# Expert units of a mixture-of-experts layer: another order of TensorE's blocks, and a shorter split of the folded masks that VectorE does later

## The chip, the cores and the metric

One core of a Trainium2 chip runs the whole program. The metric is the device time of one execution in microseconds (us). Besides the time of the program there is a profile of one execution: which instruction ran when on TensorE (PE for matmuls, PEld for its weight loads), VectorE (DVE), ScalarE (ACT), GpSimd (POOL), and when SyncE (SP) issued DMAs.

## The reference

The layer is a cross attention with a residual, followed by a mixture of experts on the normalized result, with a residual too. The change touches only the experts. Cut to them:

```
x  = hidden_states                      # 2048 tokens x 256
w_dense = top-6 of softmax(x @ gate_weight.T) over 64 slots
flat = w_dense[:, inv_mapping]          # 8 experts x 8 slots
scalar = flat.sum(-1); soft = softmax(flat, empty slots masked)
for each expert f, with w = soft[:, f]:
    xe   = x + w @ mask_up_W.T                      # "masks"
    gate = silu(fused(xe, gate_W, gate_qa, gate_qb, gate_scale, w))
    up   =      fused(xe, up_W,   up_qa,   up_qb,   up_scale,   w)
    out += scalar[:, f] * fused(gate * up, down_W, down_qa, down_qb, down_scale, w)
fused(x, W, qa, qb, s, w) = x @ W.T + s * sum_k w_k (x @ qa_k.T) @ qb_k.T   # rank 8
out += shared expert (silu(x@Wg)*(x@Wu))@Wd
```

The intermediate width of an expert is 176, that of the shared expert 352.

## The kernel before, in words

Attention fills the first half of the run. Then come the router and the shared expert, and from about 588 us the routed experts. Their work is cut into 32 **units**: 8 experts times 4 chunks of 512 tokens, unit n being chunk n mod 4 of expert n div 4. Everything is kept transposed, features in the partitions, tokens in the free dimension.

Each engine has its own list of instructions, written by hand, and semaphores between them. On TensorE the blocks of a unit n are:

- `base(n)` (L1617), 18 matmuls: gate, up and the packed rest of both from x. Weights and x are split in a high and a low part (fp32r), so each product takes three matmuls per half of the features.
- `base_masks(n)` (L1633), 3 bf16 matmuls: the mask term. `w @ mask_up_W.T` is folded through the expert's weights: `WM = mask_up_W x W1` (`fold`, L1600, once for each expert, into PSUM bank `OUT_A`), so the mask term is WM times the slot weights WT.
- `low_in(n)` (L1608, L1609), 7 matmuls into bank `OUT_A`: x times the low-rank input factors.
- `mix(n)` (L1640 to L1642): the weighted low-rank product `aw` times QB, added to gate and up. L1640 and L1641 use half of the rows each and run side by side.
- `low_down(n)` (L1648): hidden values times the low-rank down factors, into `OUT_A`.
- `down(n, half)` (L1659), two halves of 4 fp32 matmuls each (8 passes in the trace).

VectorE has `weigh_low(n)` (L1920: `aw` from `OUT_A`), `hidden(n)` (L1924, L1927: up times the silu that ScalarE made, L1792), `weigh_down(n)` (L1934: reads `OUT_A` of low_down), `add(n, half)` (L1945: into x1), and once for each expert `read_fold` (L1899: the folded masks out of `OUT_A`), `high_w1` (L1895: high part of the next expert's weights) and `split_fold` (L1904 to L1910). The last one turns the fp32 folded masks, held six times over in 48 rows (six products of three bf16 parts of the masks with three parts of the slot weights), into bf16: each row keeps the part that its term needs. GpSimd takes the low part of the next weights (`low_w1`, L1485) as soon as `high_w1` is done, then scales QB (L1491) and DW (L1493) for the expert after (from the third expert on). SP issues all loads; those of the next expert's W1 wait for `low_w1`.

`OUT_A` is a single bank that low_in, low_down and fold share in turn, so each must wait until VectorE has read what was there before: `dw_done` (weigh_down), `aw_done` (weigh_low), `wm_read` (read_fold). TensorE works two units ahead: gate and up of unit n+2 are made while unit n is brought down. The loop over units before is, on TensorE:

```
mix(n+1); low_down(n); base(n+2); base_masks(n+2); [fold(next expert)]; down(n,0); low_in(n+2); down(n,1)
```

and on VectorE:

```
hidden(n+1); weigh_down(n); [read_fold]; add(n,0); weigh_low(n+2); add(n,1); [high_w1; split_fold]
```

where the blocks in brackets come in the first unit of each expert but the last. A first fold and split (expert 0) stand ahead, between the last blocks of the shared expert, whose `sh_hidden` (L1884) on VectorE comes behind the split and whose down product (L1590) waits for it.

Of the kernel before, what the change touches and what calls it, by code (L numbers as in the profile page):

```python
# [1307 lines left out]
def ffn(nc, g, out):  # L1308
# [3 lines left out]
    with ExitStack() as ctx:  # L1312
        def sb(n, s, d=F32):
            return ctx.enter_context(nc.sbuf_tensor(n, s, d))
# [14 lines left out]
        WB = [sb(f"WB_{j}", [P, TOK]) for j in range(2)]  # L1329
        WT = [sb(f"WT_{j}", [P, TOK], BF16) for j in range(2)]  # L1330
        WM = [sb(f"WM_{j}", [P, W1C], BF16) for j in range(2)]
        mu_w, part, terms = sb("mu_w", [P, W1C]), sb("part", [P, W1C], BF16), sb("terms", [P, 3])
        aw = sb("aw", [P, CH])
        sg, hh = sb("sg", [P, 2, 2, CH]), sb("hh", [P, 2, 2, CH])
        SHW = sb("SHW", [P, 2, 2 * PADDED])
# [44 lines left out]
        with nc.Block() as block:  # L1380
# [136 lines left out]
            def _(pe):  # L1517
# [79 lines left out]
                def fold(f):  # L1597
                    pe.wait_ge(w1_in, 32 * (f + 1))
                    for k in range(2):
                        ins = pe.matmul(bank(OUT_A), MU[:, k, :], W1[:, k, :], start=(k == 0), stop=(k == 1))  # L1600
                    ins.then_inc(wm_full, 1)

                def low_in(n):
                    f = n // NCH
                    j, cols = f % 2, cols_of(n)
                    for t, (w, x) in enumerate(((W1hi[j], xhi), (W1hi[j], xlo), (W1lo[j], xhi))):
                        for k in range(2):
                            pe.matmul(bank(OUT_A), w[:, k, 3 * P:4 * P], x[:, k, cols], start=(t + k == 0), stop=False)  # L1608
                    pe.matmul(bank(OUT_A), WM[j][:, 3 * P:4 * P], WT[j][:, cols], start=False, stop=True  # L1609
                              ).then_inc(a_full, 1)  # L1610
# [9 lines left out]
                def masks_ready(n):  # L1620
                    f = n // NCH
                    if n % NCH == 0:
                        pe.wait_ge(wm_done, f + 1)
                        if f:
                            pe.wait_ge(wt_in[f % 2], 48 * ((f + 1) // 2))
                    if n < NCH and n % 2 == 0:
                        pe.wait_ge(wt_half[n // 2], 48)

                def base_masks(n):
                    j, cols = n // NCH % 2, cols_of(n)  # L1630
                    masks_ready(n)
                    for i in range(3):
                        pe.matmul(out_bank(n, i), WM[j][:, i * P:(i + 1) * P], WT[j][:, cols], start=False, stop=False)  # L1633

                def mix(n):
                    j = n // NCH % 2
                    if n % NCH == 0:
                        pe.wait_ge(scaled, 2 * (n // NCH) + 2)
                    pe.wait_ge(aw_done, n + 1)
                    pe.matmul(out_bank(n, 0), QB[j][0:64, 0:P], aw[0:64, :], start=False, stop=True)  # L1640
                    pe.matmul(out_bank(n, 1), QB[j][64:P, 0:P], aw[64:P, :], start=False, stop=True)  # L1641
                    pe.matmul(out_bank(n, 2), QB[j][:, P:2 * P], aw[:], start=False, stop=True).then_inc(g_full, 1)  # L1642

                def low_down(n):
                    pe.wait_ge(h_done, 2 * n + 2)
                    for k in range(2):
                        for s in range(2):
                            ins = pe.matmul(bank(OUT_A)[64 * s:64 * s + 64, 0:D], DA[n // NCH % 2][:, k, :],  # L1648
                                            hh[:, n % 2, k, s * D:(s + 1) * D], start=(k == 0), stop=(k == 1))
                    ins.then_inc(d_full, 1)  # L1650

                def down(n, half):
                    if 2 * n + half:
                        pe.wait_ge(y_done, 2 * n + half)
                    else:
                        pe.wait_ge(sh_added, 2 * NCH)
                    for i in (2 * half, 2 * half + 1):
                        for k in range(2):
                            ins = pe.matmul(bank(OUT_Y)[:, (i % 2) * D:(i % 2 + 1) * D], hh[:, n % 2, k, i * P:(i + 1) * P],  # L1659
                                            DW[n // NCH % 2][:, k, :], start=(k == 0), stop=(k == 1))  # L1660
                    ins.then_inc(y_full, 1)
# [34 lines left out]
                pe.wait_ge(p0_done[0], 1)  # L1696
                base(1)
                pe.wait_ge(wm_read, 1)
                masks_ready(0)
                low_in(0)  # L1700
                base_masks(0)
                base_masks(1)
                mix(0)
                low_in(1)
                for n in range(UNITS):
                    if n + 1 < UNITS:
                        mix(n + 1)
                    low_down(n)
                    if n + 2 < UNITS:
                        if (n + 2) % NCH == 0:  # L1710
                            pe.wait_ge(w1lo_done, (n + 2) // NCH + 1)
                        base(n + 2)
                        base_masks(n + 2)
                    pe.wait_ge(dw_done, n + 1)
                    if n % NCH == 0 and n // NCH + 1 < EXPERTS:
                        fold(n // NCH + 1)
                    down(n, 0)
                    if n % NCH == 0 and n // NCH + 1 < EXPERTS:
                        pe.wait_ge(wm_read, n // NCH + 2)
                    if n + 2 < UNITS:  # L1720
                        low_in(n + 2)
                    down(n, 1)

            @block.scalar
            def _(act):
# [71 lines left out]
            def _(dve):  # L1797
# [103 lines left out]
                def split_fold(f):  # L1901
                    j = f % 2
                    dve.wait_ge(wm_read, f + 1)
                    c.link(dve.tensor_copy(part[:], mu_w[:]))  # L1904
                    c.did(dve.tensor_scalar(WM[j][:], part[:], terms[:, 0:1], None, ALU.mult))  # L1905
                    c.link(dve.tensor_tensor(mu_w[:], mu_w[:], part[:], ALU.subtract))  # L1906
                    c.link(dve.tensor_copy(part[:], mu_w[:]))
                    c.link(dve.tensor_tensor(mu_w[:], mu_w[:], part[:], ALU.subtract))
                    c.link(dve.scalar_tensor_tensor(WM[j][:], part[:], terms[:, 1:2], WM[j][:], ALU.mult, ALU.add))
                    dve.scalar_tensor_tensor(WM[j][:], mu_w[:], terms[:, 2:3], WM[j][:], ALU.mult, ALU.add  # L1910
                                             ).then_inc(wm_done, 1)

                def weigh_low(n):
# [8 lines left out]
                def hidden(n):  # L1922
                    dve.wait_ge(sg_done, 2 * n + 1)
                    dve.tensor_tensor(hh[:, n % 2, 0, :], bank(3 * (n % 2) + 1), sg[:, n % 2, 0, :], ALU.mult  # L1924
                                      ).then_inc(h_done, 1)
                    dve.wait_ge(sg_done, 2 * n + 2)
                    dve.tensor_tensor(hh[0:I2, n % 2, 1, :], bank(3 * (n % 2) + 2)[64:64 + I2, :],  # L1927
                                      sg[64:64 + I2, n % 2, 1, :], ALU.mult).then_inc(h_done, 1)

                def weigh_down(n):  # L1930
                    dve.wait_ge(d_full, n + 1)
                    t0 = n % NCH * CH
                    for s in range(2):
                        ins = dve.tensor_tensor(hh[64:P, n % 2, 1, s * D:(s + 1) * D], bank(OUT_A)[64 * s:64 * s + 64, 0:D],  # L1934
                                                WB[n // NCH % 2][64 * s:64 * s + 64, t0 + s * D:t0 + (s + 1) * D], ALU.mult)
                    ins.then_inc(dw_done, 1)
# [51 lines left out]
                sh_hidden(11)  # L1988
                sh_add(3)
                weigh_low(0)  # L1990
                dve.wait_ge(g_full, 1)
                weigh_low(1)
                hidden(0)
                for n in range(UNITS):
                    if n + 1 < UNITS:
                        hidden(n + 1)
                    weigh_down(n)
                    fresh = n % NCH == 0 and n // NCH + 1 < EXPERTS
                    if fresh:
                        read_fold(n // NCH + 1)  # L2000
                    add(n, 0)
                    if n + 2 < UNITS:
                        weigh_low(n + 2)
                    add(n, 1)
                    if fresh:
                        high_w1(n // NCH + 1)
                        split_fold(n // NCH + 1)


def everything(nc, g, ctx):  # L2010
# [118 lines left out]
def lay_out(i):  # L2129
# [49 lines left out]
    w1[:, :, 2 * P:2 * P + I2], w1[:, :, 2 * P + 64:2 * P + 64 + I2] = gT[:, :, P:], uT[:, :, P:]  # L2179
    w1[:, :, 3 * P:3 * P + 64], w1[:, :, 3 * P + 64:] = qa("gate_qa"), qa("up_qa")  # L2180
    o["w1T"] = halves(w1)
    mu, rows = z(EXPERTS, D, P), z(P, 3)
    for t, (a, _) in enumerate(TERMS):
        mu[:, :, t * SLOTS:(t + 1) * SLOTS] = f(E + "mask_up_W")
        rows[t * SLOTS:(t + 1) * SLOTS, a] = 1
    o["muP"], o["term_rows"] = halves(mu), rows
    qb = lambda n: f(E + n).transpose(0, 1, 3, 2).reshape(EXPERTS, E_ALL, -1)
    q = z(EXPERTS, P, 2 * P)
# [35 lines left out]
```

## Time and profile before

| what | us |
|---|---|
| three runs | 1061.71, 1066.97 (median), 1068.05 |
| the profiled execution's own time | 1061.74 |
| its span in the profile | 1060.0 |
| TensorE busy with matmuls | 906.4 (86% of the span) |
| VectorE busy | 582.0 (55%) |
| ScalarE busy | 317.6 (30%) |
| GpSimd busy | 127.3 (12%) |

The span leaves out 1.7 us at the ends of the execution. Matmuls are pipelined: a matmul's record is longer than the distance to the next one's start, so durations on TensorE are read here as the distance between starts. "Idle before" is the time in which an engine had nothing running before an instruction, with the instruction that released it behind the arrow. The granted clock is the share of TensorE's full clock (2.4 GHz) that it was given in a stretch.

### The profile page before, as it was taken

Reading aid. Unit: us, or ns where it says so; the run is one execution under the profiler, and the core shown is the slowest. Engines: PE = TensorE matmul, PEld = TensorE weight load, DVE = VectorE, ACT = ScalarE, POOL = GpSimd, SP = SyncE. Lnnn points to the kernel's source line nnn. Section 1 sums busy time; section 2 is a strip of 40 time slices with the busy share of each in tenths; the row PEclk is TensorE's granted clock in tenths of the full one; section 3 lists DMA queues with packets and bytes.
Section 4 is the critical chain, followed back from the end, with each engine's and each line's share of the span. In section 5 each row is a group of like instructions: output and inputs, shape, how many; then the busy total and the mean of one; then the engine's idle time right before and its main releaser. Section 6 shows DMA issues by size and latency. Waiting matters only on the chain.

```text
span 1060.0 us, 13220 instructions
## 1 busy us (share of the span) xinstructions
PE 906.4 (86%) x5229; PEld 587.1 (55%) x5260; DVE 582.0 (55%) x1281; ACT 317.6 (30%) x546; POOL 127.3 (12%) x113
## 2 busy tenths in 40 slices
PE   1457989898989897772998999899898989898996
PEld 1134555555555555451686656566566656565664
DVE  1267685868586867653984253535435363535333
ACT  0114666565666665561351000000000000000000
POOL 1031130302030202002531000101001010101000
PEclk9968999998999998997699999999999999999999
DMA  4300000000000000003004210303021211202001
GB/s 152 103 22 25 2 25 1 27 1 26 1 26 1 1 1 1 1 1 107 19 6 101 63 33 3 87 8 89 8 65 33 60 38 30 67 3 63 1 20 59
DMA packets 20059, 36.62 MB, mean 35 GB/s; under 512 B 3560, under 2 KB 14056, under 8 KB 18968
## 3 DMA queue, kind: packets, MB, share of 16 engines
q1 hardware_dynamic: 19848, 34.67, 12.2%
q10 hardware_dynamic: 144, 1.05, 0.3%
q8 instruction: 43, 0.70, 0.3%
q14 instruction: 24, 0.20, 0.1%
HBM read 32.30 MB, written 3.41 MB: 34 GB/s over the span
## 4 chain that ended last, share of the span: by engine, by line
PE 41%; DVE 10%; issue 2%; ACT 1%; POOL 0%; DVEq 0%; ACTq 0%
PE psum L1659 11%; PE psum L1617 10%; PE psum L1608 4%; PE psum L1642 2%; PE psum L1640 2%; PE psum L1575 2%; PE psum L1648 2%; PE psum L1590 2%; DVE WM L1905 2%; PE psum L1633 1%; PE psum L1600 1%; DVE mu_w L1906 1%; DVE x L1945 1%; DVE hh L1934 1%; PE psum L1609 1%
## 5 line engine op out<-in xcount | busy, mean ns | idle before, releaser
L1077 ACT ACTIVATE s_PT<-psum 128x1024 f32<-128x1024 f32 x128 | 131.6, 1028 | 97.6 <-PE psum L923 96.1
L1659 PE MATMUL psum<-DW,hh 128*128 128x256 f32 x512 | 127.9, 395 | 23.1 <-DVE hh L1934 21.2
L1792 ACT ACTIVATE sg<-psum 128x512 f32<-128x512 f32 x32 | 19.1, 598 | 424.3 <-PE psum L1642 424.3
L1945 DVE SCALAR_TENSOR_TENSOR x<-psum,sums,x 128x256 f32<-128x256 f32 x128 | 56.1, 480 | 142.9 <-PE psum L1659 142.9
L1659 PEld LDWEIGHTS psum<-DW,hh 128*128 128x128 f32 x512 | 100.4, 198 | 46.0 <-DVE hh L1934 25.5
L1238 DVE TENSOR_REDUCE s_mx<-psum 128x2 f32<-128x514 f32 x128 | 88.3, 690 | 54.0 <-PE psum L937 53.7
L937 PE MATMUL psum<-s_KT,s_QX 49*128 49x512 f32 x256 | 65.8, 511 | 41.2 <-DVE s_mx L1239 41.2
L1239 DVE TENSOR_REDUCE s_mx<-psum 128x2 f32<-128x510 f32 x128 | 86.9, 679 | 0.0
L1013 PE MATMUL psum<-s_PT,s_Vx 128*17 128x256 f32 x1280 | 81.4, 403 | 1.1 <-ACT s_PT L1077 1.1
L992 PE MATMUL psum<-wkv,s_ctxT 128*128 128x512 f32 x160 | 77.4, 617 | 1.0 <-ACT s_Vx L1104 0.8
L937 PEld LDWEIGHTS psum<-s_KT,s_QX 49*128 49x128 f32 x256 | 24.5, 188 | 90.8 <-DVE s_mx L1239 56.4
L1485 POOL TENSOR_TENSOR W1lo<-W,W1hi 128x1024 fp32r<-128x1024 f32 x8 | 19.3, 2410 | 380.8 <-DVE W1hi L1895 380.8
L1617 PE MATMUL psum<-xhi,W1hi 128*128 128x512 f32 x192 | 62.8, 408 | 0.0
L1617 PE MATMUL psum<-xlo,W1hi 128*128 128x512 f32 x192 | 59.4, 390 | 0.0
L1617 PE MATMUL psum<-xhi,W1lo 128*128 128x512 f32 x192 | 59.3, 390 | 0.0
L923 PE MATMUL psum<-s_QX,s_KT 53*128 53x256 f32 x512 | 54.6, 292 | 3.9 <-ACT s_PT L1077 3.8
L1013 PEld LDWEIGHTS psum<-s_PT,s_Vx 128*17 128x17 f32 x1280 | 35.9, 102 | 36.4 <-issue 12.2
L923 PEld LDWEIGHTS psum<-s_QX,s_KT 53*128 53x128 f32 x512 | 48.8, 193 | 12.7 <-ACT s_PT L1077 5.0
L1924 DVE TENSOR_TENSOR hh<-psum,sg 128x512 f32<-128x512 f32 x32 | 22.1, 690 | 44.6 <-ACT sg L1792 44.6
L961 PE MATMUL psum<-idf,s_Ktok 128*128 128x128 f32 x256 | 42.6, 291 | 3.7 <-POOL s_Ktok L899 3.7
L992 PEld LDWEIGHTS psum<-wkv,s_ctxT 128*128 128x128 f32 x160 | 29.0, 196 | 29.2 <-issue 25.0
L952 PE MATMUL psum<-idf,s_Qtok 128*128 128x128 f32 x256 | 43.3, 293 | 0.0
(196 smaller groups left out, 1457.5 us busy)
## 6 DMA issues: line engine op xcount, KB each, us to landing
WB<-w_dram SPq DMA_DIRECT2D x14, 512.0 KB
s_ctxT<-in_ctxT SPq DMA_DIRECT2D x8, 640.0 KB, 4.1
W<-in_w1T SPq DMA_DIRECT2D x8, 512.0 KB, 3.5
DW<-in_downT SPq DMA_DIRECT2D x8, 256.0 KB, 9.7
out<-x SPq DMA_DIRECT2D x4, 512.0 KB, 2.9
x<-in_x SPq DMA_DIRECT2D x1, 1792.0 KB, 10.7
wkv<-in_wkvT ACTq DMA_DIRECT2D x1, 1024.0 KB
MU<-in_muP SPq DMA_DIRECT2D x8, 128.0 KB, 3.7
```

The costliest lines, as they stand in the source:

```text
L923: ins = pe.matmul(bank(2 + a)[:, kk * SQ:(kk + 1) * SQ], KT[BLOCK * a:BLOCK * a + S_ROWS, hp, k * P:(k + 1) * P], QX2[BLOCK * a:BLOCK * a ...
L937: ins = pe.matmul(bank(a), QX1[BLOCK * a:BLOCK * a + M_ROWS, hp, qt * P:(qt + 1) * P], KT[BLOCK * a:BLOCK * a + M_ROWS, hp, :], start=True ...
L952: ins = pe.transpose(o[:, i * SQ + qt * P:i * SQ + (qt + 1) * P], Qtok[b % 2][:, qt, 2 * hp:2 * hp + 2, :].rearrange("p h e -> p (h e)"), ...
L961: ins = pe.transpose(o[:, k * P:(k + 1) * P], Ktok[b % 2][:, k, 2 * hp:2 * hp + 2, :].rearrange("p h e -> p (h e)"), idf[:])
L992: ins = pe.matmul(o, ctxT[b % 2][:, s, kk, :], g["wkv"][:, w, kk, :], start=(n == 0), stop=(n == len(todo) - 1))
L1013: ins = pe.matmul(bank(O_BANK)[32 * i:32 * i + HD + 1, SQ * txt:SQ * txt + SQ], Vx[b % 3][:, s, gr * GRP + i, :], PT[:, u % 8, i % 2, k % ...
L1077: act.activation(PT[:, u % 8, :, :, :].rearrange("p a k n -> p (a k n)"), pair(1), ACT.Exp).then_inc(s_free, 1)
L1238: dve.tensor_reduce(mx[:, qt, 2 * hp:2 * hp + 2, 0:1], s_[:, :, 0:IMG], AX, ALU.max)
L1239: dve.tensor_reduce(mx[:, qt, 2 * hp:2 * hp + 2, 1:2], s_[:, :, IMG:NT * P], AX, ALU.max).then_inc(m_free, 1)
L1617: pe.matmul(out_bank(n, i), w[:, k, i * P:(i + 1) * P], x[:, k, cols], start=(t + k == 0), stop=False)
L1659: ins = pe.matmul(bank(OUT_Y)[:, (i % 2) * D:(i % 2 + 1) * D], hh[:, n % 2, k, i * P:(i + 1) * P], DW[n // NCH % 2][:, k, :], start=(k == ...
L1945: ins = dve.scalar_tensor_tensor(x1[:, t, :], bank(OUT_Y)[:, (i % 2) * D:(i % 2 + 1) * D], sums[:, t, f:f + 1], x1[:, t, :], ALU.mult, ALU ...
```

## The change

Four things are altered.

1. TensorE's loop: `low_in(n+2)` now stands directly behind `base_masks(n+2)`, ahead of `down(n,0)`; `mix(n+2)` stands between the halves of down n, `low_down(n+1)` behind the second half, and `fold` just ahead of the second half.
2. VectorE's loop: `hidden(n+2)` and `weigh_down(n+1)` now stand ahead of `high_w1` and `split_fold`, and what follows the split is `weigh_low(n+3)`.
3. `split_fold` has four operations instead of seven. A row that needs part a has -1 in a columns of `terms` and subtracts the parts before it from the fp32 value; the last write rounds.
4. Ahead of the loop, units 0 and 1 go one after the other (masks, low_in, mix each) and `low_down(0)` follows.

```diff
@@ tensor, ahead of the loop and in it
-                masks_ready(0)
+                base_masks(0)
                 low_in(0)
-                base_masks(0)
+                mix(0)
                 base_masks(1)
-                mix(0)
                 low_in(1)
+                mix(1)
+                low_down(0)
                 for n in range(UNITS):
-                    if n + 1 < UNITS:
-                        mix(n + 1)
-                    low_down(n)
+                    fresh = n % NCH == 0 and n // NCH + 1 < EXPERTS
                     if n + 2 < UNITS:
...
                         base(n + 2)
                         base_masks(n + 2)
                     pe.wait_ge(dw_done, n + 1)
-                    if n % NCH == 0 and n // NCH + 1 < EXPERTS:
-                        fold(n // NCH + 1)
-                    down(n, 0)
-                    if n % NCH == 0 and n // NCH + 1 < EXPERTS:
-                        pe.wait_ge(wm_read, n // NCH + 2)
                     if n + 2 < UNITS:
                         low_in(n + 2)
+                    down(n, 0)
+                    if n + 2 < UNITS:
+                        mix(n + 2)
+                    if fresh:
+                        fold(n // NCH + 1)
                     down(n, 1)
+                    if fresh:
+                        pe.wait_ge(wm_read, n // NCH + 2)
+                    if n + 1 < UNITS:
+                        low_down(n + 1)
@@ vector, split_fold
                     c.link(dve.tensor_copy(part[:], mu_w[:]))
-                    c.did(dve.tensor_scalar(WM[j][:], part[:], terms[:, 0:1], None, ALU.mult))
-                    c.link(dve.tensor_tensor(mu_w[:], mu_w[:], part[:], ALU.subtract))
+                    c.link(dve.scalar_tensor_tensor(mu_w[:], part[:], terms[:, 0:1], mu_w[:], ALU.mult, ALU.add))
                     c.link(dve.tensor_copy(part[:], mu_w[:]))
-                    c.link(dve.tensor_tensor(mu_w[:], mu_w[:], part[:], ALU.subtract))
-                    c.link(dve.scalar_tensor_tensor(WM[j][:], part[:], terms[:, 1:2], WM[j][:], ALU.mult, ALU.add))
-                    dve.scalar_tensor_tensor(WM[j][:], mu_w[:], terms[:, 2:3], WM[j][:], ALU.mult, ALU.add
+                    dve.scalar_tensor_tensor(WM[j][:], part[:], terms[:, 1:2], mu_w[:], ALU.mult, ALU.add
                                              ).then_inc(wm_done, 1)
@@ vector, ahead of the loop and in it
                 weigh_low(0)
-                dve.wait_ge(g_full, 1)
+                hidden(0)
                 weigh_low(1)
-                hidden(0)
+                hidden(1)
+                weigh_down(0)
                 for n in range(UNITS):
-                    if n + 1 < UNITS:
-                        hidden(n + 1)
-                    weigh_down(n)
-                    fresh = n % NCH == 0 and n // NCH + 1 < EXPERTS
-                    if fresh:
-                        read_fold(n // NCH + 1)
-                    add(n, 0)
+                    more = n // NCH + 1 < EXPERTS
                     if n + 2 < UNITS:
                         weigh_low(n + 2)
+                    add(n, 0)
+                    if n % NCH == 0 and more:
+                        read_fold(n // NCH + 1)
                     add(n, 1)
-                    if fresh:
+                    if n + 2 < UNITS:
+                        hidden(n + 2)
+                    if n + 1 < UNITS:
+                        weigh_down(n + 1)
+                    if n % NCH == 0 and more:
                         high_w1(n // NCH + 1)
                         split_fold(n // NCH + 1)
```

`terms` shrinks to two columns, filled by the host: `rows[t * SLOTS:(t + 1) * SLOTS, 0:a] = -1`.

TensorE in the unit with the second expert's next fold, before, from the end of the mask matmuls on (L1600 fold, L1659 down, L1608 and L1609 low_in, L1640 to L1642 mix, L1648 low_down):

```order
L1633 MATMUL psum<-WT,WM 128x512 x3
L1600 MATMUL psum<-W,MU 128x512 [waits f_w1_in,f_dw_done]
...
L1659 MATMUL psum<-DW,hh 128x256 [waits f_y_done]
...
L1608 MATMUL psum<-xhi,W1hi 128x512 [waits f_wm_read]
...
L1609 MATMUL psum<-WT,WM 128x512
L1659 MATMUL psum<-DW,hh 128x256 [waits f_y_done]
...
L1640 MATMUL psum<-aw,QB 128x512 [waits f_aw_done]
...
L1648 MATMUL psum<-hh,DA 64x256 [waits f_h_done]
```

The same place now:

```order
L1633 MATMUL psum<-WT,WM 128x512 x3
L1608 MATMUL psum<-xhi,W1hi 128x512 [waits f_dw_done]
...
L1609 MATMUL psum<-WT,WM 128x512
L1659 MATMUL psum<-DW,hh 128x256 [waits f_y_done]
...
L1640 MATMUL psum<-aw,QB 128x512 [waits f_aw_done]
...
L1600 MATMUL psum<-W,MU 128x512 [waits f_w1_in]
...
L1659 MATMUL psum<-DW,hh 128x256 [waits f_y_done]
...
L1648 MATMUL psum<-hh,DA 64x256 [waits f_h_done,f_wm_read]
```

Low_in moved ahead of the first half of down, mix ahead of the second, the fold behind the mix; the last wait for `dw_done` sits at low_in.

VectorE in the same unit, before, from the second half's adds on:

```order
L1945 SCALAR_TENSOR_TENSOR x<-psum,sums,x 128x256 [waits f_y_done,f_y_full]
...
L1895 CAST W1hi<-W 128x1024 [waits f_w1_in]
L1904 CAST part<-mu_w 128x512 [waits f_wm_read]
L1905 TENSOR_SCALAR WM<-part,terms 128x512 [waits f_dvc]
L1906 TENSOR_TENSOR mu_w<-mu_w,part 128x512
L1907 CAST part<-mu_w 128x512 [waits f_dvc]
L1908 TENSOR_TENSOR mu_w<-mu_w,part 128x512 [waits f_dvc]
L1909 SCALAR_TENSOR_TENSOR WM<-part,terms,WM 128x512 [waits f_dvc]
L1910 SCALAR_TENSOR_TENSOR WM<-mu_w,terms,WM 128x512 [waits f_dvc]
L1924 TENSOR_TENSOR hh<-psum,sg 128x512 [waits f_sg_done]
L1927 TENSOR_TENSOR hh<-psum,sg 48x512 [waits f_sg_done]
L1934 TENSOR_TENSOR hh<-psum,WB 64x256 [waits f_d_full]
```

And now (the edit moves the line numbers behind it by up to three: W1hi is L1898, L1907 to L1910 are the split):

```order
L1945 SCALAR_TENSOR_TENSOR x<-psum,sums,x 128x256 [waits f_y_done,f_y_full]
...
L1924 TENSOR_TENSOR hh<-psum,sg 128x512 [waits f_sg_done]
L1927 TENSOR_TENSOR hh<-psum,sg 48x512 [waits f_sg_done]
L1934 TENSOR_TENSOR hh<-psum,WB 64x256 [waits f_d_full]
...
L1898 CAST W1hi<-W 128x1024 [waits f_w1_in]
L1907 CAST part<-mu_w 128x512 [waits f_wm_read]
L1908 SCALAR_TENSOR_TENSOR mu_w<-part,terms,mu_w 128x512 [waits f_dvc]
L1909 CAST part<-mu_w 128x512 [waits f_dvc]
L1910 SCALAR_TENSOR_TENSOR WM<-part,terms,mu_w 128x512 [waits f_dvc]
L1920 TENSOR_TENSOR aw<-psum,WB 128x512 [waits f_a_full]
```

Hidden and weigh_down moved ahead of the split, which lost three operations; the operation queued behind it is now weigh_low.

## Rows read from the trace of the kernel before

**Rows 1.** Timeline of TensorE: start, length, line, operands [idle before, releaser]
```profile
618.78 0.69 PE L1640 MATMUL psum<-aw,QB 64*128 64x512 f32 x1
...
647.17 0.69 PE L1640 MATMUL psum<-aw,QB 64*128 64x512 f32 x1
...
649.28 1.08 PE L1648 MATMUL psum<-hh,DA 128*64 128x256 f32 x8
...
658.29 0.39 PE L1609 MATMUL psum<-WT,WM 128*128 128x512 bf16 x1
658.52 1.89 PE L1659 MATMUL psum<-DW,hh 128*128 128x256 f32 x8
660.34 0.69 PE L1640 MATMUL psum<-aw,QB 64*128 64x512 f32 x1
...
675.22 0.69 PE L1640 MATMUL psum<-aw,QB 64*128 64x512 f32 x1
...
686.13 3.06 PE L1659 MATMUL psum<-DW,hh 128*128 128x256 f32 x8 [2.73 <-DVE hh L1934]
...
693.04 0.69 PE L1640 MATMUL psum<-aw,QB 64*128 64x512 f32 x1
...
1038.60 0.69 PE L1640 MATMUL psum<-aw,QB 64*128 64x512 f32 x1
```

**Rows 2.** Timeline of VectorE around one split of the folded masks
```profile
676.12 0.69 DVE L1895 CAST W1hi<-W 128x1024 fp32r<-128x1024 f32 x1
676.72 0.42 DVE L1904 CAST part<-mu_w 128x512 bf16<-128x512 f32 x1
677.18 2.35 DVE L1905 TENSOR_SCALAR WM<-part,terms 128x512 bf16<-128x512 bf16 x1
679.45 1.22 DVE L1906 TENSOR_TENSOR mu_w<-mu_w,part 128x512 f32<-128x512 f32 x1
...
683.11 0.75 DVE L1910 SCALAR_TENSOR_TENSOR WM<-mu_w,terms,WM 128x512 bf16<-128x512 f32 x1
683.77 0.68 DVE L1924 TENSOR_TENSOR hh<-psum,sg 128x512 f32<-128x512 f32 x1
```

**Rows 3.** Waits of TensorE, 590 to 1060 us: total, times, longest
```profile
PE psum L1659 <- DVE hh L1934: 21.2, 9, 2.7
```

**Rows 4.** Windows: stretch, PE, PEld, DVE, ACT, POOL busy, granted clock, DMA share, GB/s
```profile
687.00:690.40 3.40, 3.40 (x10) 2.67 (x9) 0.88 (x2) 0.00 (x0) 0.00 (x0) 0.51 0.02 5
...
803.00:806.40 3.40, 2.28 (x10) 2.00 (x11) 1.27 (x4) 0.00 (x0) 0.00 (x0) 1.00 0.00 0
```

**Rows 5.** Timeline of GpSimd beside the same split
```profile
676.95 2.43 POOL L1485 TENSOR_TENSOR W1lo<-W,W1hi 128x1024 fp32r<-128x1024 f32 x1 [54.00 <-DVE W1hi L1895]
679.34 0.79 POOL L1491 TENSOR_TENSOR QB<-QB,QS 128x256 f32<-128x256 f32 x1
```

**Rows 6.** Timeline of VectorE: one weigh_low, unit without a fold
```profile
658.72 0.69 DVE L1920 TENSOR_TENSOR aw<-psum,WB 128x512 f32<-128x512 f32 x1 [0.74 <-PE psum L1609]
```

**Rows 7.** Timeline of VectorE and ScalarE, first split, in the shared expert
```profile
576.73 0.35 DVE L1905 TENSOR_SCALAR WM<-part,terms 128x512 bf16<-128x512 bf16 x1
577.00 0.68 DVE L1906 TENSOR_TENSOR mu_w<-mu_w,part 128x512 f32<-128x512 f32 x1
...
580.36 0.68 DVE L1884 TENSOR_TENSOR shh<-psum,sh_sg 128x512 f32<-128x512 f32 x1
...
578.33 0.60 ACT L1762 ACTIVATE sh_sg<-psum 128x512 f32<-128x512 f32 x1 [3.91 <-PE psum L1575]
```

**Rows 8.** Timeline of TensorE: down products of the shared expert
```profile
562.75 5.45 PE L1590 MATMUL psum<-SHD,shh 128*128 128x256 f32 x24 [1.41 <-DVE shh L1884]
...
581.10 7.11 PE L1590 MATMUL psum<-SHD,shh 128*128 128x256 f32 x24 [2.80 <-DVE shh L1884]
```

**Rows 9.** Timeline of TensorE: mix of unit 1, and the end of unit 30
```profile
603.89 0.69 PE L1640 MATMUL psum<-aw,QB 64*128 64x512 f32 x1 [0.85 <-DVE aw L1920]
...
1043.81 1.99 PE L1659 MATMUL psum<-DW,hh 128*128 128x256 f32 x8 [2.02 <-DVE hh L1934]
```

More of the change, by code:

```diff
@@ L1331, in ffn @@
         WM = [sb(f"WM_{j}", [P, W1C], BF16) for j in range(2)]
-        mu_w, part, terms = sb("mu_w", [P, W1C]), sb("part", [P, W1C], BF16), sb("terms", [P, 3])
+        mu_w, part, terms = sb("mu_w", [P, W1C]), sb("part", [P, W1C], BF16), sb("terms", [P, 2])
         aw = sb("aw", [P, CH])
@@ L2181, in lay_out @@
     o["w1T"] = halves(w1)
-    mu, rows = z(EXPERTS, D, P), z(P, 3)
+    mu, rows = z(EXPERTS, D, P), z(P, 2)
     for t, (a, _) in enumerate(TERMS):
         mu[:, :, t * SLOTS:(t + 1) * SLOTS] = f(E + "mask_up_W")
-        rows[t * SLOTS:(t + 1) * SLOTS, a] = 1
+        rows[t * SLOTS:(t + 1) * SLOTS, 0:a] = -1
     o["muP"], o["term_rows"] = halves(mu), rows
```

## The prediction

> **What bounds the kernel now.** I read the timeline of TensorE over the routed experts first. One unit, from one mix to the next, takes 13.17 us (647.17 to 660.34) with no idle time in it: TensorE is the bound there, and nothing on another engine shortens a unit. A unit with a fold takes 14.88 (660.34 to 675.22), 1.71 of it the fold. The unit behind it takes 17.82 (675.22 to 693.04): before the first half of down TensorE stands still for 2.73, and the 8 passes behind the gap last 3.06 instead of 1.89 [rows 1]. Why it stands still shows on VectorE: behind the adds come the cast of W1 and the seven operations of the split, 676.12 to 683.77, 7.65 us, and only then hidden and weigh_down, which free the bank and the hidden values that down needs [rows 2]. The waits say how often: down waited for weigh_down 9 times, 21.2 us [rows 3]. Two of these are in the tail (2.0 and 1.0), so seven, one for each split inside the loop, make 18.2.
>
> The sum of what the splits cost is best read over a long stretch. From the mix of unit 2 (618.78) to that of unit 31 (1038.60) are 419.82 us [rows 1]; 29 units of 13.17 and six folds of 1.71 are 392.2. **27.6 us** are left over in seven places, 18.2 of it waiting and 9.4 what follows: behind one such gap the granted clock is 0.51, the lower level of 1.2 GHz, for 3.4 us, behind another of the same length it stays at 1.00 [rows 4]. The fall came right behind the gap, TensorE having had nothing to do for 2.73 us.
>
> **The unit itself.** The new order holds the same blocks, and none of them gets shorter. What costs time between blocks is a change of the shape in which the array is used (half the rows in L1640, half the columns in L1648): the second half of down takes 1.82 up to the mix [rows 1], about 0.1 of it such a change. There are four changes in a unit in both orders (into and out of the half rows, into and out of the half columns). So I take 0 for the 30 units; bounds, by that 0.1 at one place more or fewer, are -3 and +3 us.
>
> **The stalls.** Let L be the start of low_down(n+1) in a unit with a fold, which now stands where mix stood (675.22). VectorE finishes the adds at L+0.9, as it did when W1hi started there, and goes on with hidden and weigh_down: 2.3 us (683.77 to 686.13, when down was released) [rows 1, 2]. From L+3.2 on it runs the cast of W1 and the split. Low_down and down no longer wait for them, so the old wait goes in all seven places. Late next is weigh_low(n+3), and for it mix(n+3). Low_in ends its last matmul 9.01 behind L in the old order (649.28 to 658.29); without the first half of down between, some 1.8, that matmul starts at L+7.2. The mix can start 2.05 later (658.29 to 660.34), at L+9.25 [rows 1]. Weigh_low takes 0.69, with some 0.05 to the release, so VectorE has to be free by L+8.5: **5.3 us for cast and split**.
>
> What they take: the W1 cast starts the clock, the first cast follows at +0.60, the next operation at +1.06 [rows 2]. With nothing beside them the rest is scalar_tensor_tensor 0.75, cast 0.42, scalar_tensor_tensor 0.75 with 0.04 between: +3.1, inside the 5.3. But GpSimd starts the low part of W1 at +0.83 and holds on until +3.26, and then scales QB [rows 5]. VectorE's operations beside it were held: L1905 took 2.35 and ended 0.15 behind GpSimd's end, alone it took 0.35; L1906, a tensor_tensor with two inputs in SBUF, took 1.22 beside the scaling, alone 0.68 [rows 2, 5, 7]. No row shows a scalar_tensor_tensor beside GpSimd; L1910 is 0.75 with GpSimd done [rows 2]. Bounds: not held, split done at +4.3 (the cast behind it still waits for GpSimd), no stall; held like its nearest row, L1906: the first ends at +3.9, the cast, held by QB, at +4.8, the second, held by DW, at about +5.9. Then weigh_low starts at L+9.1, mix at L+9.75, **0.5 us late**. I take held, for six splits (beside the first GpSimd has no scaling to do, and it ends at +5.1): 6 x 0.5 = 3 us. A gap of 0.5 should not bring the clock down.
>
> Here a rule bears on the case. The Trainium skill (SBUF — State Buffer, section Who interferes with whom) says that a VectorE instruction with two SBUF inputs contends with a GpSimd instruction that reads SBUF, and that whichever issues second is fully blocked. Both new scalar_tensor_tensors have two SBUF inputs, so by the rule both are held and the sum is the one below; by the 0.75 that their own kind shows, taken away from GpSimd, it is 3 us less. The trace agrees for L1906; for a scalar_tensor_tensor it shows nothing.
>
> **The first split** is in the shared expert. From 576.73 to 580.36, 3.63 us, six operations held back sh_hidden [rows 7]. Three remain, 0.75, 0.42 and 0.75 with gaps: VectorE is free at 578.7, but ScalarE's silu ends only at 578.93. Sh_hidden starts at 578.95, **1.4 us** earlier. TensorE's gap of 2.80 before the down product becomes 1.4, and just such a gap (1.41) earlier left the same 24 passes at 5.45 us, while behind the 2.80 they took 7.11 [rows 8]. So another **1.7** goes. Bounds for it: 0 and 1.7.
>
> **Start and tail.** Units 0 and 1 now each wait for their own weigh_low: mix 0.85 late once before [rows 9]; now twice. From the last low_in matmul to mix it takes 0.43 (658.29 to 658.72), 0.69 and 0.05, less the 0.23 of the matmul, 0.95 each [rows 1, 6]: **+1.1** with rounding. In the tail down(29,1) moves behind the last mix (that one starts 1.8 earlier), but weigh_down(30) is now queued behind add(29,1) and hidden(31): it ends some 7.3 behind the mix, where down was released 5.2 behind it before (1038.60 to 1043.81) [rows 1, 9]; **+0.3**. The fold stands some 4 us later in its unit than before; its reader read_fold has the 1.7 of the second half of down to finish in 0.7, as before. SP's load of the next W1 waits for the low part of W1, which comes 2.3 us later in a period of 54 and is asked for a whole expert later: 0.
>
> Sum: -27.6 - 1.4 - 1.7 + 3.0 + 1.1 + 0.3 = **-26.3**. Against the profiled execution's own 1061.74 that gives 1035.4. The median of the three runs is 5.2 above that execution. Part of such a spread is how many gaps bring the clock down (four of six of 2.73 did, the earlier 1.78 did not), and these gaps go; the rest is in attention, which is unchanged. I carry a third: 1035.4 + 1.6 = **1037**.
>
> **Rivals.**
> - *Scalar_tensor_tensor is not held by GpSimd*: -3, 1034. For it: nothing in the rows contradicts. Against: L1906. Chance 0.18.
> - *The clock falls all the same*, at places without a gap: the 9.4 stay, 1046. For it: of equal gaps some brought a fall and some not, so something besides the gap counts. Against: between the splits no unit is longer than 13.17. Chance 0.10.
> - *The split still comes too late*: if it stays at its 7.65, VectorE is free at L+10.8, mix starts at 11.6, 2.3 late, seven times 16, and the clock's 9.4 return: 1037 - 3 + 25.8 = 1060, no change. It needs GpSimd to hold every operation of the split. Chance 0.06.
> - *OUT_A becomes the bound in every unit, slower.* Low_in is now 1.8 closer behind low_down, with weigh_down between, which is queued behind the adds and hidden(n+2). Low_in may start at L+5.8, weigh_down ends at L+3.2: a margin of 2.6. If ScalarE and VectorE were 4.0 later than I place them, each of 30 units would wait 1.4: +42, 1079. It decides from 2.6 on, and costs over 1% from about 3.8. Against: VectorE works 5 us in a unit of 13. Chance 0.02.
> - *The reordering does nothing of what it names and the stalls move elsewhere in part*, half of 27.6 lost: 1051. Chance 0.05.
> - The forecast: 0.59.
>
> **Range and chances.** The forecast with its bounds (clock at the first split, -3 to +3 in the units, the spread of the runs) reaches from about 1031 to 1043; up to 1047 it takes in the clock rival. Left out are the late split, most of the half-lost gain and the slower case. Range 1031 to 1047. One per cent, 10.7 us, is about what a measurement of this kernel tells from no change. Faster by more than that: 0.91; within: 0.07; slower: 0.02.
>
> **What would show it.** Right: down waits for weigh_down only in the tail; unit behind a fold 13.2 to 13.7; scalar_tensor_tensor L1908 near 2.8 us, L1910 near 1.2; mix waits for aw up to 0.5 in six units; granted clock 1.00 from 590 to 1040; the last down product of the shared expert near 5.45 us. Wrong: steady units off 13.17, a low clock inside the experts, or waits of low_in for weigh_down.

## The result: 2.5% less, and where it came from

The changed kernel takes 1038.18 us (median of four runs, 1036.06 to 1043.67), the kernel before 1065.72 (four runs: a fourth, 1064.46, joined the three that stand ahead of the prediction). The ratio is 0.9748, 95% interval 0.9704 to 0.9792. It is estimated from all runs of both kernels, so it is not exactly the quotient of the two medians. The profiled execution took 1037.94 us, with a span of 1036.2.

TensorE in the changed kernel, timeline (start, length, line, operands, idle before and its releaser). First the blocks around the first split, then the mixes of units 1 and 2, then a unit with a fold and the one behind it, then the last mix and the release of the last-but-one down:

```profile
576.27 1.88 PE L1600 MATMUL psum<-W,MU 128*128 128x512 f32 x4
...
582.35 5.45 PE L1590 MATMUL psum<-SHD,shh 128*128 128x256 f32 x24 [1.41 <-DVE shh L1887]
...
604.48 0.69 PE L1640 MATMUL psum<-aw,QB 64*128 64x512 f32 x1 [0.78 <-DVE aw L1920]
...
615.92 0.69 PE L1640 MATMUL psum<-aw,QB 64*128 64x512 f32 x1
...
670.35 0.69 PE L1640 MATMUL psum<-aw,QB 64*128 64x512 f32 x1
...
672.37 1.88 PE L1600 MATMUL psum<-W,MU 128*128 128x512 f32 x4
674.08 1.89 PE L1659 MATMUL psum<-DW,hh 128*128 128x256 f32 x8
675.90 1.08 PE L1648 MATMUL psum<-hh,DA 128*64 128x256 f32 x8
...
683.23 0.39 PE L1609 MATMUL psum<-WT,WM 128*128 128x512 bf16 x1
683.45 1.89 PE L1659 MATMUL psum<-DW,hh 128*128 128x256 f32 x8
685.74 0.69 PE L1640 MATMUL psum<-aw,QB 64*128 64x512 f32 x1 [0.40 <-DVE aw L1920]
...
687.76 1.89 PE L1659 MATMUL psum<-DW,hh 128*128 128x256 f32 x8
689.58 1.08 PE L1648 MATMUL psum<-hh,DA 128*64 128x256 f32 x8
...
1012.91 0.69 PE L1640 MATMUL psum<-aw,QB 64*128 64x512 f32 x1
...
1020.00 1.99 PE L1659 MATMUL psum<-DW,hh 128*128 128x256 f32 x8 [2.17 <-DVE hh L1934]
```

The gap of 2.73 before down, with the slow passes behind it [rows 1], is gone. In its place the unit with a fold has a wait of mix for weigh_low: 15.39 us from 670.35 to 685.74, which is 13.17 + 1.71 for the fold + 0.51. The gap in the shared expert is 1.41 instead of 2.80, and the 24 passes behind it last 5.45 instead of 7.11 [rows 8].

TensorE's waits in the changed kernel, 590 to 1000 us (total, times, longest), to be set beside [rows 3]:

```profile
PE psum L1640 <- DVE aw L1920: 4.1, 8, 0.9
```

Two of the eight are the start (0.94 and 0.78), six are the 0.40 above. Nothing waits for weigh_down there any more. Over the experts up to 1035 us the granted clock is 1.00 (stretch; busy time of PE, PEld, DVE, ACT, POOL; clock, DMA share, GB/s):

```profile
590.00:1035.00 445.00, 430.59 (x1844) 284.38 (x1873) 190.38 (x330) 37.96 (x64) 28.50 (x19) 1.00 0.17 42
```

VectorE and GpSimd around the same split, changed kernel, to be set beside [rows 2, 5]:

```profile
679.13 0.69 DVE L1898 CAST W1hi<-W 128x1024 fp32r<-128x1024 f32 x1
679.74 0.42 DVE L1907 CAST part<-mu_w 128x512 bf16<-128x512 f32 x1
680.20 2.75 DVE L1908 SCALAR_TENSOR_TENSOR mu_w<-part,terms,mu_w 128x512 f32<-128x512 bf16 x1
682.99 0.84 DVE L1909 CAST part<-mu_w 128x512 bf16<-128x512 f32 x1
683.87 1.10 DVE L1910 SCALAR_TENSOR_TENSOR WM<-part,terms,mu_w 128x512 bf16<-128x512 bf16 x1
684.99 0.69 DVE L1920 TENSOR_TENSOR aw<-psum,WB 128x512 f32<-128x512 f32 x1
...
679.97 2.43 POOL L1485 TENSOR_TENSOR W1lo<-W,W1hi 128x1024 fp32r<-128x1024 f32 x1 [51.99 <-DVE W1hi L1898]
682.36 1.19 POOL L1491 TENSOR_TENSOR QB<-QB,QS 128x256 f32<-128x256 f32 x1
683.63 0.79 POOL L1493 TENSOR_TENSOR DW<-DW,DS 64x256 f32<-64x256 f32 x1
```

L1908 starts 0.23 behind GpSimd's L1485 and ends 0.55 behind its end: 2.75 us. In the first split of the same kernel, with GpSimd idle, it took 0.75 (at 579.37). GpSimd's L1491 then takes 1.19 instead of the 0.79 it took before: it ends 0.60 behind L1908's end, which fits its having waited in turn for L1908. The two engines seem to take turns.

### The profile page after: what moved, and what is told of

It reads as the page before. It is cut to its first block, busy times and chain, and to the rows that moved or that the text cites. A ratio compares the mean times of both kernels' runs of the same rounds, so it can differ in the third digit from the quotient of the medians.

```text
span 1036.2 us, 13171 instructions
## 1 busy us (share of the span) xinstructions
PE 898.9 (87%) x5229; PEld 581.5 (56%) x5260; DVE 565.5 (55%) x1257; ACT 317.4 (31%) x546; POOL 128.0 (12%) x113
## 4 chain that ended last, share of the span: by engine, by line
PE 39%; DVE 10%; issue 2%; ACT 0%; DVEq 0%
PE psum L1617 11%; PE psum L1659 10%; PE psum L1608 3%; PE psum L1640 3%; PE psum L1642 3%; PE psum L1648 2%; DVE mu_w L1908 2%; PE psum L1590 2%; PE psum L1633 1%; PE psum L1575 1%; PE psum L1600 1%; DVE xhi L1828 1%; DVE x L1945 1%; DVE hh L1934 1%; PE psum L1609 1%
## 5 line engine op out<-in xcount | busy, mean ns | idle before, releaser
L1659 PE MATMUL psum<-DW,hh 128*128 128x256 f32 x512 | 121.4, 380 | 5.1 <-DVE hh L1934 3.1
L1659 PEld LDWEIGHTS psum<-DW,hh 128*128 128x128 f32 x512 | 97.3, 191 | 31.8 <-issue 14.4
L1013 PE MATMUL psum<-s_PT,s_Vx 128*17 128x256 f32 x1280 | 85.7, 419 | 1.1 <-ACT s_PT L1077 1.1
L1920 DVE TENSOR_TENSOR aw<-psum,WB 128x512 f32<-128x512 f32 x32 | 22.1, 692 | 114.8 <-PE psum L1609 114.5
L1485 POOL TENSOR_TENSOR W1lo<-W,W1hi 128x1024 fp32r<-128x1024 f32 x8 | 19.3, 2412 | 363.4 <-DVE W1hi L1898 363.4
L923 PEld LDWEIGHTS psum<-s_QX,s_KT 53*128 53x128 f32 x512 | 49.1, 195 | 13.2 <-ACT s_PT L1077 5.1
L1617 PEld LDWEIGHTS psum<-xhi,W1hi 128*128 128x128 f32 x192 | 33.7, 188 | 16.9 <-issue 11.5
```

What stands on the lines that cost most here:

```text
L923: ins = pe.matmul(bank(2 + a)[:, kk * SQ:(kk + 1) * SQ], KT[BLOCK * a:BLOCK * a + S_ROWS, hp, k * P:(k + 1) * P], QX2[BLOCK * a:BLOCK * a ...
L1013: ins = pe.matmul(bank(O_BANK)[32 * i:32 * i + HD + 1, SQ * txt:SQ * txt + SQ], Vx[b % 3][:, s, gr * GRP + i, :], PT[:, u % 8, i % 2, k % ...
L1617: pe.matmul(out_bank(n, i), w[:, k, i * P:(i + 1) * P], x[:, k, cols], start=(t + k == 0), stop=False)
```

## The experiments

The attention half is the same code in all kernels, but the first fold (L1600, in the shared expert) starts anywhere from 571.2 to 577.3 us in the ten traces. Why is not shown: the mean granted clock before 570 us is 0.91 to 0.93 in all of them and does not put the starts in order. So small effects are read from that fold's start to the end of the span, in the profiled execution, beside the runs' medians. Units are read as the distance from mix to mix. A ratio is against runs of the kernel before made beside that kernel: their median was 1065.72 for the first comparison, 1061.75 for e1 to e4, and 1062.52 for the changed kernel again and e5 to e7. "Split" gives the number of operations and, where a time stands, the time from the start of the W1 cast to the end of the split.

| kernel | split | split stands | TensorE's order | fold 0 to end | median, ratio to before |
|---|---|---|---|---|---|
| before | 7 operations, 7.7 us | ahead of hidden | old | 573.63 to 1060.0: 486.4 | 1065.72 |
| changed | 4, 5.9 | behind weigh_down | new | 576.27 to 1036.2: 459.9 | 1038.18, 0.9748 |
| changed, again | as above | as above | new | 571.15 to 1031.1: 460.0 | 1034.74, 0.9749 |
| e1 | 7 operations | behind weigh_down | new | 572.42 to 1056.4: 484.0 | 1057.97, 0.9976 |
| e2 | 4 | ahead of hidden | old | 574.25 to 1037.0: 462.8 | 1039.68, 0.9792 |
| e3 | 4, ahead of the W1 cast | behind weigh_down | new | 574.40 to 1034.2: 459.8 | 1035.83, 0.9744 |
| e4 | 4 | behind weigh_down | old | 576.42 to 1036.5: 460.1 | 1036.81, 0.9762 |
| e5 | 4, ahead of the W1 cast | behind weigh_down | old | 573.49 to 1029.2: 455.7 | 1033.74, 0.9734 |
| e6 | as e5 | as e5 | old, full rows first in mix | 577.31 to 1027.8: 450.5 | 1029.51, 0.9688 |
| e7 | as changed | as changed | new, full rows first in mix | 572.75 to 1036.6: 463.9 | 1038.12, 0.9774 |

For e2, e4 and e7 the 95% interval of the ratio ends at 0.9833, 0.9800 and 0.9808: less than before beyond the spread, but not surely by 2%.

**e1: the old split back in the changed kernel.**

```diff
-                    c.link(dve.scalar_tensor_tensor(mu_w[:], part[:], terms[:, 0:1], mu_w[:], ALU.mult, ALU.add))
+                    c.did(dve.tensor_scalar(WM[j][:], part[:], terms[:, 0:1], None, ALU.mult))
+                    c.link(dve.tensor_tensor(mu_w[:], mu_w[:], part[:], ALU.subtract))
                     c.link(dve.tensor_copy(part[:], mu_w[:]))
...
```

> The changed kernel with the old split of seven operations put back; both new orders stay. Theory (the gain comes from what stands between the queue of VectorE and TensorE's next need): the split ends 7.65 us behind the start of the W1 cast instead of 5.8, weigh_low(n+3) is late, mix waits about 2.35 us in six places and 1.15 in the first, 15 us instead of 3. In the shared expert the gap is 2.8 again (+1.4) with the slow clock behind it (+1.7). 1053 if no other gap brings the granted clock down, up to 1064 if all six do. Rival (the order of TensorE's blocks gives the gain, the split is a detail): 1041 at most.

Measured 1057.97, ratio 0.9976 (0.9935 to 1.0017): no difference from the kernel before can be measured. TensorE's timeline at one of the late mixes:

```profile
688.28 0.69 PE L1640 MATMUL psum<-aw,QB 64*128 64x512 f32 x1 [2.31 <-DVE aw L1923]
```

Its waits, 590 to 1030 us:

```profile
PE psum L1640 <- DVE aw L1923: 16.9, 9, 2.3
```

And two windows of 3.4 us, each right behind such a gap:

```profile
745.10:748.50 3.40, 3.40 (x6) 1.32 (x7) 0.73 (x2) 0.00 (x0) 0.00 (x0) 0.52 0.02 5
688.28:691.68 3.40, 3.40 (x13) 2.01 (x14) 0.72 (x2) 1.16 (x2) 0.00 (x0) 1.00 0.00 0
```

With the seven operations behind weigh_down, it is mix that waits, 2.31 us in six places; 16.9 less the two waits of the start is 15.2, where 15 were expected, and behind four of the six gaps the clock fell to the lower level for 3.4 us. The long split only moved its stall from down to mix. Both new orders together, without the shorter split, are worth nothing that the medians can tell. In the one trace of each kernel they are worth 2.4 us (484.0 against 486.4), although the clock fell once more in e1, in the tail.

**e2: the short split alone, in the kernel before** (split_fold and `terms` as in the change, nothing else).

> The kernel before with only the split of four operations; both old orders stay. Theory: hidden starts 1.9 us earlier behind the split, down waits 0.86 instead of 2.73 in six places and 0.3 in the first (5.5 us), no gap long enough for the clock to fall, the shared expert 3.1 us earlier, no dearer start: 1039 to 1040, nearly all of the gain. Rival (the orders give the gain): above 1052.

Measured 1039.68, 0.9792 (0.9751 to 0.9833). TensorE at the place of the old stall:

```profile
680.04 1.99 PE L1659 MATMUL psum<-DW,hh 128*128 128x256 f32 x8 [0.83 <-DVE hh L1931]
```

The gap is 0.83 for 0.86 expected; the unit is 14.27, 0.27 more than 13.17 plus the gap (what follows a stop takes that much longer). No fall of the clock in the experts. Of the 26.5 us between fold and end, 23.6 come from the shorter split alone. The expected 1039 to 1040 was hit; the rival, that the orders give the gain, falls.

**e3: the split ahead of the W1 cast**, in the changed kernel.

```diff
                     if n % NCH == 0 and more:
-                        high_w1(n // NCH + 1)
                         split_fold(n // NCH + 1)
+                        high_w1(n // NCH + 1)
```

> The changed kernel with the cast of W1 behind the split instead of ahead of it, so that GpSimd starts when the split is over. Theory (the scalar_tensor_tensor is held by GpSimd): L1908 takes 0.75 instead of 2.75, L1910 0.75 instead of 1.10, the cast 0.43, the six waits of mix of 0.5 us go: 3 us less, 1035. Rival (its length beside GpSimd has another cause, such as its operand types): L1908 stays at 2.75 and the time at 1038.

VectorE and GpSimd, e3, same place, and TensorE's mixes of units 1 and 31:

```profile
677.72 0.75 DVE L1908 SCALAR_TENSOR_TENSOR mu_w<-part,terms,mu_w 128x512 f32<-128x512 bf16 x1
678.50 0.43 DVE L1909 CAST part<-mu_w 128x512 bf16<-128x512 f32 x1
678.97 0.75 DVE L1910 SCALAR_TENSOR_TENSOR WM<-part,terms,mu_w 128x512 bf16<-128x512 bf16 x1
679.64 0.68 DVE L1898 CAST W1hi<-W 128x1024 fp32r<-128x1024 f32 x1
...
680.47 2.37 POOL L1485 TENSOR_TENSOR W1lo<-W,W1hi 128x1024 fp32r<-128x1024 f32 x1 [52.05 <-DVE W1hi L1898]
682.80 0.72 POOL L1491 TENSOR_TENSOR QB<-QB,QS 128x256 f32<-128x256 f32 x1
...
602.60 0.69 PE L1640 MATMUL psum<-aw,QB 64*128 64x512 f32 x1 [0.78 <-DVE aw L1920]
...
1008.20 0.69 PE L1640 MATMUL psum<-aw,QB 64*128 64x512 f32 x1
```

The same instruction with the same operands takes 0.75 with GpSimd idle and 2.75 beside it. So it is GpSimd, not the operand types. The six waits are gone (units with a fold 14.93), and the stretch from the mix of unit 1 to that of unit 31 is 405.6 us (602.6 to 1008.2) instead of 408.4 (604.5 to 1012.9): 2.8 for 3 expected. In the profiled execution 2.7 of this were lost again in the tail (from the last mix to the end 26.0 instead of 23.3), where the clock fell behind the gap of 2.2:

```profile
1016.40:1023.20 6.80, 5.83 (x17) 3.60 (x17) 1.32 (x4) 0.00 (x0) 0.00 (x0) 0.50 0.00 0
```

The medians (1035.83 here, 1038.18 and 1034.74 for the changed kernel) can't tell 3 us; the trace can.

**e4: TensorE's old order, with the short split in its new place.**

```diff
                     weigh_down(n)
+                    if n % NCH == 1 and n // NCH + 1 < EXPERTS:
+                        high_w1(n // NCH + 1)
+                        split_fold(n // NCH + 1)
                     fresh = n % NCH == 0 and n // NCH + 1 < EXPERTS
...
                     add(n, 1)
-                    if fresh:
-                        high_w1(n // NCH + 1)
-                        split_fold(n // NCH + 1)
```

> The split of four operations and VectorE's new place for it (behind hidden and weigh_down of the next unit), but TensorE's order of the kernel before, start included. Theory (TensorE's order gives nothing by itself): no wait in any unit, since weigh_low behind the split is needed only about 11 us behind mix; units of 13.17 as before; start 1.0 us cheaper. 4 us less than the changed kernel, 1034. Rival (TensorE's grouping of blocks has a share): units longer than 13.17 or waits for the split, 1040 or more.

Measured 1036.81 and 460.1, not the 4 us less that the theory wanted. TensorE and VectorE:

```profile
684.86 1.99 PE L1659 MATMUL psum<-DW,hh 128*128 128x256 f32 x8 [0.46 <-DVE x L1942]
...
682.78 1.11 DVE L1907 SCALAR_TENSOR_TENSOR WM<-part,terms,mu_w 128x512 bf16<-128x512 bf16 x1
683.93 0.88 DVE L1942 SCALAR_TENSOR_TENSOR x<-psum,sums,x 128x256 f32<-128x256 f32 x2
```

I had followed only the aw chain. Also queued behind the split is the add of the first half of down, and the second half writes the same bank: it waits, 0.46 in the record and 0.73 in the unit (13.90), in six units. That took the 4.4 back.

**e5: e4 with the split ahead of the W1 cast.**

> TensorE's order of the kernel before, the short split behind hidden and weigh_down, and the W1 cast behind the split. In the run with the cast ahead, the second half of down waited 0.73 us in six units, because its bank's reader, the add of the first half, is queued behind the split. Theory (that wait is GpSimd's hold on the split, 2.8 us longer than alone): the split is over 2.8 us earlier, the wait is gone, all units 13.17, from the fold to the end 455.7, 4.2 less than the changed kernel; about 1034. Rival (the add is late for another reason): units of 13.9 stay, 460.

455.7 from fold to end, as expected to the tenth, and every unit 13.17. Waits of TensorE, e5, 590 to 1040 us, are those of the start and the tail only:

```profile
PE psum L1659 <- DVE hh L1931: 3.0, 2, 2.0
PE psum L1659 <- DVE x L1942: 1.9, 2, 1.0
PE psum L1640 <- DVE aw L1917: 0.9, 1, 0.9
```

So TensorE's new order adds nothing once the split is out of GpSimd's way. The kernel to set beside e5 is e3, which has the same split and differs in TensorE's order and the order of VectorE that goes with it. Without the 2.7 of its tail, e3's 459.8 would be 457.1; e5 has 455.7. Of the 4.2 us that e5 is below the changed kernel, then, 2.8 are GpSimd's hold and 1.4 the old order, 1.0 of them its cheaper start.

**e6 and e7: the sequence inside mix.**

```diff
+                    pe.matmul(out_bank(n, 2), QB[j][:, P:2 * P], aw[:], start=False, stop=True)
                     pe.matmul(out_bank(n, 0), QB[j][0:64, 0:P], aw[0:64, :], start=False, stop=True)
-                    pe.matmul(out_bank(n, 1), QB[j][64:P, 0:P], aw[64:P, :], start=False, stop=True)
-                    pe.matmul(out_bank(n, 2), QB[j][:, P:2 * P], aw[:], start=False, stop=True).then_inc(g_full, 1)
+                    pe.matmul(out_bank(n, 1), QB[j][64:P, 0:P], aw[64:P, :], start=False, stop=True).then_inc(g_full, 1)
```

> The same with the three matmuls of mix in another sequence: the one over all rows (L1642) first, then the two over half of the rows. The array's shape then changes three times in a unit instead of four: full to half rows, half rows to half columns, half columns to full. Theory (each change costs about 0.2 us, and a unit is the sum of its blocks and changes): units 12.97, 6 us less than the run beside it, from the fold to the end 449.7, about 1028. Rival (what costs is leaving and entering the full shape, so the direct change between the halves costs both): units stay at 13.17.

> The changed kernel with the same other sequence inside mix. Here the half rows lie between two full-shape blocks either way, four changes in a unit as before. Theory (the count of changes decides): units of 13.17 and 15.39 unchanged, 459.9 from the fold to the end, about 1038. Rival (the sequence itself, its weight loads, saves time): also 0.1 to 0.2 less in each unit.

TensorE in one unit of e6 (here L1640 is the matmul over all rows):

```profile
645.32 1.02 PE L1640 MATMUL psum<-aw,QB 128*128 128x512 f32 x2
646.80 0.59 PE L1641 MATMUL psum<-aw,QB 64*128 64x512 f32 x1
...
647.33 1.08 PE L1648 MATMUL psum<-hh,DA 128*64 128x256 f32 x8
...
656.58 1.89 PE L1659 MATMUL psum<-DW,hh 128*128 128x256 f32 x8
658.31 1.02 PE L1640 MATMUL psum<-aw,QB 128*128 128x512 f32 x2
```

The second half of down now takes 1.73 (656.58 to 658.31) up to mix instead of 1.82 [rows 1], and the unit 12.99 (645.32 to 658.31) instead of 13.17. That is 0.17 to 0.18 for the one change of shape less (the other plain units are 12.99 to 13.01), 0.20 expected, and 5.2 us from fold to end. Median 1029.51, ratio 0.9688 (0.9654 to 0.9722): **less than both kernels**; its slowest run, 1029.63, is below the fastest of the changed kernel measured beside it, 1032.90. By the Trainium skill (TensorEngine Tiling (Array Packing), section Key Properties) changing the tiling mode drains TensorE. The trace agrees in that a change costs time, here 0.17 to 0.18 us; what happens in the array it does not show.

In e7 the count of changes is the same as in the changed kernel, and so are the plain units, 13.17: the sequence by itself saves nothing. The units with a fold are 15.49 instead of 15.39 and the ones behind them 13.28 instead of 13.17, together 0.21 more, which I had not expected:

```profile
666.80 1.02 PE L1640 MATMUL psum<-aw,QB 128*128 128x512 f32 x2
...
682.29 1.13 PE L1640 MATMUL psum<-aw,QB 128*128 128x512 f32 x2 [0.40 <-DVE aw L1920]
...
683.88 0.59 PE L1641 MATMUL psum<-aw,QB 64*128 64x512 f32 x1
...
684.41 1.99 PE L1659 MATMUL psum<-DW,hh 128*128 128x256 f32 x8
686.33 1.08 PE L1648 MATMUL psum<-hh,DA 128*64 128x256 f32 x8
...
695.57 1.02 PE L1640 MATMUL psum<-aw,QB 128*128 128x512 f32 x2
```

The rows place it. From the first half of down to mix both kernels take 2.29 here (680.00 to 682.29 in e7, 683.45 to 685.74 in the changed kernel), since both wait for aw. Then the second half of down takes 1.92 in e7 (684.41 to 686.33) and 1.82 in the changed kernel (687.76 to 689.58): there the change of shape out of the half rows lies in the open, while the change ahead of mix, which the changed kernel has, was hidden in the wait. That is half of the 0.21. The other half lies in mix, 2.12 (682.29 to 684.41) against 2.02 (685.74 to 687.76), and 2.01 in e7's plain units: behind the stop it took 0.1 longer in this sequence and not in the other. Why is not shown. Six times 0.21 is 1.3; the rest of e7's 463.9, 2.8, is the tail, where the clock fell for 6.8 us as in e3.

## Why the prediction was right, and where it was not

- *The stalls, -27.6 + 3.0.* From the mix of unit 2 to that of unit 31 there are now 396.99 us (615.92 to 1012.91). The first fold of the loop now lies inside this stretch, so it holds 29 x 13.17 + 7 x 1.71 = 393.9, and 3.1 are left over: six times 0.51 for six times 0.5. The old 27.6 are gone, the 9.4 of slow clock among them.
- *Scalar_tensor_tensor held by GpSimd.* The term that rested on the nearest row only. Forecast: split done 5.9 behind the W1 cast's start, with the first held to +3.9. Measured: 684.99 - 679.13 = 5.86, held to 682.95 - 679.13 = 3.82. Had it not been held, the sum would have been 3 us off. By the rule of the Trainium skill (SBUF — State Buffer, section Who interferes with whom) a VectorE instruction with two SBUF inputs contends with a GpSimd instruction that reads SBUF, and the later one is blocked. The trace agrees (0.75 alone in e3, 2.75 here), but not to the last tenth: L1908 ended only 0.55 behind GpSimd's end, so some 0.2 of its 0.75 had been done before.
- *The unit, 0.* 13.17 in both orders, and e6 and e7 show why: four changes of shape either way. The bounds of -3 to +3 were too narrow, though: they took 0.1 for a change, and e6 shows 0.17 to 0.18, which is some 5 us for one change more or fewer in each unit. The 0.1 is only the part that shows ahead of mix (1.82 against 1.73).
- *The first split, -1.4 - 1.7.* From the first fold to the first base 14.23 us before (573.63 to 587.86), 11.18 now (576.27 to 587.45): -3.05.
- *Start, +1.1.* From the first base to that of unit 2, 19.16 before and 20.16 now: +1.0. The mixes waited 0.94 and 0.78.
- *Tail, +0.3: too dear.* Down was released 7.09 behind the last mix, not 7.3, and the mix is 1.82 earlier; from the last mix to the end 21.40 before, 23.29 now, so +0.07.
- *Sum.* -26.3 forecast, -26.5 from the first fold to the end. The profiled executions differ by 23.8 (1061.74 to 1037.94) because the unchanged part before the fold was 2.6 longer in this one. The medians differ by 27.5.
- *The step from the profiled execution to the median, +1.6, was a guess* that came out within 1.2 us of 1038.18 without having been shown. The same kernel's median was 1034.74 on another occasion, and the start of the first fold alone spreads over 6.2 us. Most of the spread I can see lies in the unchanged half; how much the vanished gaps had added can't be said, with one trace of the kernel before.
- *What the prediction did not ask:* which part earns the gain. It gave the two orders and the shorter split one common term. e1 and e2 take it apart: the shorter split alone is worth 23.6 of 26.5; the orders alone move the stall from down to mix. Together with the short split, the orders bring 2.9 more, and by e4 the place of the split alone brings 2.7 of those.

- *Signs and small sums.* The 0.5 was to show in the unit behind a fold, 13.2 to 13.7. It shows in the unit that holds the fold, 15.39, and the one behind it is 13.17, because the fold now stands behind mix. In the rival of the late split, 16 and 9.4 are 25.4 and not 25.8; e1, which has the old split in the first place too, lost 24.1 from fold to end. In the rival of the bank, a loss of 1% from 3.8 on holds against the profiled execution; against the median of 1066.97 it is about 3.95.

In the expectations, e4 missed (the add queued behind the split was overlooked), and e7 by 0.2 in six fold units with the unit behind each.

## What to carry to other kernels

When a long operation sits in an in-order queue, list everything queued behind it and the time at which each is needed; moving it changes only who waits (down, mix, or the second half of down), and shortening it is what helps all of them. Look at what the operation itself waits for: here 2.8 of 5.9 us were GpSimd's hold, and swapping two lines removed them. And where TensorE has no gaps, the sequence of array shapes is still worth counting.

## What the runs showed of the hardware that was not expected

Behind a gap of TensorE the granted clock fell to 1.2 GHz in some cases and not in others of the same length: behind the gap of 2.80 in the shared expert both times, behind gaps of 2.73 in four of six (kernel before), of 2.31 in four of six (e1), of 2.16 or 2.17 in the tail in three of five traces, of 2.0 in the tail in none of five, of 1.78 (once) not, and of 1.4 and less in none inside the shared expert and the experts. In the attention half of the kernel before it fell behind a gap of 2.01 (the one ending at 296.65) and did not behind another of 2.02 (346.95). So the length alone does not decide. What does, these runs can't say; in the shared expert and the experts a gap of 1.4 us or less brought no fall in any of the ten traces.

A direct change from half rows to half columns cost no more than one change: in e6 from the second pass of L1641 (646.80) to L1648 (647.33) are 0.53. From half rows to the full array, in the kernel before, it is the same 0.53:

```profile
647.70 0.59 PE L1640 MATMUL psum<-aw,QB 64*128 64x512 f32 x1
...
648.23 1.13 PE L1642 MATMUL psum<-aw,QB 128*128 128x512 f32 x2
```
